# Another order of the lanes for five engines in a four-lane chain of graph layers

## The diff under test

The five strings of ORDER are replaced by others of the same length. Each engine still does the same steps, in each lane in the same order and with the same waits; what differs is how the lanes are interleaved on each engine.

```diff
--- before.py
+++ after.py
@@ -92,24 +92,24 @@
 LANE_STEPS = [(s, *step) for s in STEPS for step in STEPS[s]]
 
 ORDER = {
-    "sync": ("3012012030213123"),
-    "gpsimd": ("130021002303103000101002012211112221202321120012030233333131313022201303231201233010210002010013032213110122221112330022"
-        "333030132331111322223333"),
-    "scalar": ("000012011022100102010023002100102112103000003023121211302110022031221111121222220320303231301301133130032032202203300001"
-        "333303101000203021331122103222110111111111212223200210322201220300203002000303033010101010233200333333331321121121302331"
-        "101021122220011111120212202330030322122202000020132333000110310010333311322213112012001101331122232321203112122113221330"
-        "001222221212033013333230033332223303033001001303213030330030112013121333211111111121112032210130320202332223323012222203"
-        "203013130313033333000310031112121000121100103212031111233232221133122333223223333322222323332333"),
-    "tensor": ("000100120120112020102010213020013031020102021003013210230101021010012021011232212320322000130312130311001231020132123223"
-        "222130033133132100100320321212133312212322031313111100012230323203030202020300303030131011002010331303212213120013231021"
-        "102101120112112022132033032023210230220101203100311003003132012332122310210012301321101203211020210213212133120300012023"
-        "212122110320333310311231033203223232332312302131130031330032101013221213333323313121212121103203333002333301320222202110"
-        "10330130331003132101001201210120012310133232211321132233132233233223232323233323"),
-    "vector": ("000100211302021010012001221301120203210120032210130003023101200110020312000221303032101310010203130021120012230020123011"
-        "213320011222213002321331231031011303212220123023102112120121321123332100232302013001310120330031330202300312321323321011"
-        "303113033221120200122012301021311003220120313032130232331033020131320120101013132011322012021320330202101102221021102232"
-        "100021003210312100100123132013300333232132302321301121030320312013023031222011321310213132130310132213311301122132132332"
-        "012030231032223332313012133103021300233320103231213010321120231021300121323130312203121320123233332213321332322333223323"),
+    "sync": ("3010201122332103"),
+    "gpsimd": ("013010221103230220320000000122122211121012100012001322321111123303330033230033133311200000220020323322222221012003131122"
+        "110332123331133311131333"),
+    "scalar": ("001002010121322022010002021202002201102322321021310100300222321011221332010002332131112103010201012313101002122033000031"
+        "000001000013233323332201202020212212200122020020312210011110303330111111000011200002221212110002222110022232001123100013"
+        "101110001022321102332123100000203133310333333331330001002311331322211220332211022232303322223323311123212202332303023301"
+        "113131222002002333010001113030110323033213233333003221232333133111223222222222222333331120232120031111232322011331131121"
+        "111121330113333232233332233300010222211102200112311011303311113130331311313331133000010330333303"),
+    "tensor": ("001001002121202220102012032020120203321020101232103202301021320122310200000002013231123120210002011212021003111111112030"
+        "222323001310100013202333133220210001102132201032020202331010303033110011020130022002312111200122002021203122013002131031"
+        "031102201321303102301302020102033101333301300000102031013313212122203213020232123102132032232323213101323200223302313102"
+        "313222222233012130331103103210323232233130302321233211332131313221212223132333333310121122213003313132101213233301123011"
+        "21113022323233321302022111021221310133131123110310331013030311331310303130303303"),
+    "vector": ("000110012010023212120230202012220021311022031200122233103132033001020002023301222000210102310032000010031110111122221102"
+        "211012000102012301032202321102003010210231100222202102120033103021110330303112122023010312220211011012213311220300112201"
+        "031302200110203002212131003331033131032003313323300330020100030133303130131332101003221220312012233022113223102120233002"
+        "003223113130202032223012223102001230333230022233323312323012332221312310223321100112322202321202033313333112122321221333"
+        "123220011331311122033133122133211310131200311331322330013312111231223113303113211031133111203333133110003312333310130303"),
 }
```

## The program it belongs to

```python
# --- layer 0 (adj_preln) ---
h = jnp.maximum(_layernorm(x, axis=-1), 0.0)
x = x + _L0_gnn_ref(h, adj, ...)   # 8-head masked attention, layernorm, feed-forward of 1024, layernorm
# --- layer 1 (adj_preln) ---
h = jnp.maximum(_layernorm(x, axis=-1), 0.0)
x = x + _L1_gnn_ref(h, adj, ...)   # relu(h @ W_upd + mean over neighbours of h @ W_msg + bias)
# --- layer 2 (adj_preln) ---
h = jnp.maximum(_layernorm(x, axis=-1), 0.0)
x = x + _L2_gnn_ref(h, adj, ...)   # 4 heads, additive scores by edge type, softmax, relu, layernorm per head
# --- layer 3 (adj_preln) ---
h = jnp.maximum(_layernorm(x, axis=-1), 0.0)
x = x + _L3_gnn_ref(h, adj, ...)   # 8-head masked attention
```

## The kernel as it stood

| | |
|---|---|
| time, median of 3 runs | 585.52 us (585.09 to 614.47) |
| profiled execution, span of the slowest core | 583.5 us (cores 577.2 to 583.5 us) |
| granted TensorE clock, medians of the two dies | 0.965, 0.968 |
| TensorE busy (PE) | 522.1 us, 89% |
| TensorE weight loads (PEld) | 429.3 us, 74% |
| VectorE busy (DVE) | 441.0 us, 76% |
| ScalarE busy (ACT) | 370.4 us, 63% |
| GpSimd busy (POOL) | 185.2 us, 32% |

### One profiled run, no edit

One profiled execution on the slowest core, in us unless ns is written; L12 is line 12 of the kernel. 1 busy time (PEld: TensorE's weight loads), 2 busy tenths in 40 slices (PEclk: granted clock), 3 DMA queues, 4 the chain that ended last, 5 costly groups with the idle time before them and its releaser, 6 DMA issues.

```text
span 583.5 us, 11782 instructions; the slowest of 8 cores (577.2 to 583.5 us)
## 1 busy us (share of the span) xinstructions
PE 522.1 (89%) x4170; PEld 429.3 (74%) x4170; DVE 441.0 (76%) x1616; ACT 370.4 (63%) x1083; POOL 185.2 (32%) x171
## 2 busy tenths in 40 slices
PE   1699999999898887789899999999999877989986
PEld 1698887889676674677688887888879665767864
DVE  3749656947998899868975864857788979799652
ACT  1438974644633776597878788535764615798894
POOL 1500082612545324201700542444155343133000
PEclk9969999999999899998999999999999977699999
DMA  8920000000000000010011000100000000000001
GB/s 244 289 75 2 1 2 2 2 1 3 1 1 20 2 1 2 2 56 2 1 56 55 1 2 1 37 1 2 3 1 3 1 2 1 3 0 2 21 19 37
DMA packets 10379, 13.91 MB, mean 24 GB/s; under 512 B 960, under 2 KB 9152, under 8 KB 10176
## 3 DMA queue, kind: packets, MB, share of 16 engines
q1 hardware_dynamic: 10304, 13.03, 7.3%
HBM read 10.93 MB, written 2.10 MB: 22 GB/s over the span
## 4 chain that ended last, share of the span: by engine, by line
PE 45%; DVE 24%; issue 14%; ACT 11%; DMA 3%; POOL 2%; SPq 1%; DVEq 0%; POOLq 0%; ACTq 0%
PE bank L486 36%; PE bank L591 6%; ACT pr L451 5%; ACT pT L456 3%; DMA x<-x 3%; DVE z L764 3%; DVE st L748 2%; DVE pr L803 2%; PE bank L536 2%; DVE pr L868 2%; DVE pT L822 1%; DVE z L917 1%; PE bank L606 1%; DVE ctxT L950 1%; DVE mv L751 1%
## 5 line engine op out<-in xcount | busy, mean ns | idle before, releaser
L451 ACT ACTIVATE pr<-pr,nmax 128x256 f32<-128x256 f32 x320 | 159.1, 504 | 13.9 <-DVE nmax L868 7.5
L339 POOL TENSOR_TENSOR rstd<-var,power 128x2 f32<-128x2 f32 x48 | 36.3, 756 | 282.4 <-DVE var L753 282.3
L456 ACT ACTIVATE pT<-bank 128x512 f32<-128x512 f32 x160 | 92.5, 594 | 33.7 <-PE bank L591 33.0
L803 DVE CUSTOM_DVE_ANT_0 pr<-bank,mask 128x256 f32<-128x256 f32 x256 | 93.9, 418 | 17.1 <-PE bank L486 14.8
L591 PE MATMUL bank<-ident,pr 128*128 128x128 f32 x640 | 94.0, 281 | 10.2 <-ACT pr L451 6.6
L591 PEld LDWEIGHTS bank<-ident,pr 128*128 128x128 f32 x640 | 73.0, 143 | 23.8 <-ACT pr L451 12.3
L486 PE MATMUL bank<-qk 32*128 32x256 f32 x768 | 63.6, 300 | 2.2 <-DVE qk L795 0.6
L486 PEld LDWEIGHTS bank<-qk 32*128 32x128 f32 x768 | 51.0, 191 | 16.1 <-issue 7.0
L451 ACT ACTIVATION_READ_ACCUMULATOR pr<-pr,nmax 128x1 f32 x320 | 62.8, 196 | 0.0
L486 PE MATMUL bank<-w_s,pr 128*128 128x256 f32 x256 | 61.8, 388 | 0.1
L486 PE MATMUL bank<-pT,vp 128*32 128x256 f32 (+1 forms) x640 | 52.3, 391 | 3.4 <-ACT pT L456 3.4
(11 more groups left out here) (144 smaller groups left out, 1124.8 us busy)
## 6 DMA issues: line engine op xcount, KB each, us to landing
x<-x SPq DMA_DIRECT2D x8, 256.0 KB, 2.9
adji<-adj SPq DMA_DIRECT2D x8, 256.0 KB, 3.8
out<-x SPq DMA_DIRECT2D x8, 256.0 KB, 2.1
pT<-wqkv SPq DMA_DIRECT2D x2, 768.0 KB, 9.7
rows_s<-rows SPq DMA_DIRECT2D x1, 1408.0 KB, 12.9
pT<-w SPq DMA_DIRECT2D x1, 1024.0 KB, 17.0
w_s<-w SPq DMA_DIRECT2D x1, 1024.0 KB, 8.7
pT<-wl SPq DMA_DIRECT2D x1, 512.0 KB, 10.3
```

Source lines behind the costliest of these rows:

```text
L339: nc.gpsimd.tensor_tensor(rstd[l][:], var[l][:], power[:, 0:NT], ALU.pow).then_inc(sem(l, s, "ln_rstd"), 1)
L451: nc.scalar.activation(pr[l][:, h % GROUP, t, :], pr[l][:, h % GROUP, t, :], ACT.Exp, scale=-1.0, bias=nmax[l][:, h, t:t + 1], accum_out=r ...
L456: nc.scalar.activation(pT[l][:, h % GROUP], b[h % 2][:], ACT.Copy).then_inc(sem(l, s, "pT_ready"), 1)
L803: V.tensor_tensor_reduce(pr[l][:, h % GROUP, t, :], b[h % 2][:, t, :], mask[l][:, t, :], -QSCALE, HUGE, ALU.add, ALU.min, nmax[l][:, h, t: ...
```

## Forecast, written ahead of the run

The prediction took TensorE, busy 522.1 of 584 us, as the bound, with only idle time and low clock able to move. Sum: 585.5 - 11 (middle) - 2 (end) + 4 (misfits) = 576.5 us, range 560 to 596.

## On the chip

Change in run time: +2.5%.

With the new strings the kernel took 601.75 us (median of 4 runs, 598.03 to 616.69) against 585.52 us before: the ratio to the old strings is 1.0253, 95% interval 1.0219 to 1.0287. Measured a second time beside the old strings, the unchanged new strings took 600.03 us, ratio 1.0231 (1.0181 to 1.0281). The change costs about 2.4%, or 14 us. A few executions of either kernel were disturbed and are left out of all ratios.

A forecast was written before the change was run, and what follows sets the result against it.

The forecast's parts named there:

- 11 us of gain: TensorE at 150 to 250 and 450 to 500 us: a third of 26.6 us idle plus 7 us of clock recovered.
- The 2 us forecast for the end: Near the end, where three lanes instead of two still alternate on TensorE: about 2 us gained.
- 4 us for misfits: Whole kernel: new misfits between the strings and the real durations give some 4 us back.
- The rival named beforehand: Lane 3's later stage C on VectorE repeats the 450 to 500 us stretch: about 602 us; slower by over 2%: 0.22.
- up to 7 us of clock to win in one stretch: 450 to 500 us, TensorE 40.0 us busy at clock 0.81: the lower clock is worth up to 7 us more.

## Afterwards

### Why the prediction was wrong

The forecast was 576.5 us, 1.5% faster, in a range of 560 to 596; the kernel took 601.75 us, 2.5% slower.

**The main cause.** The new order moves TensorE's hungry stretches instead of removing them, and it leaves the stalls that VectorE has at a branch in places where TensorE depends on VectorE. Of the roughly 14 us that the new strings cost, about 8 (give or take 4) come only together with the branch of stage C. With the flag load, the branch and the fallback taken out, the old strings kept their time (ratio 0.9978 to the old kernel, 0.9939 to 1.0017), while the new strings fell from 1.0231 to 1.0072, 590.3 us against 584.4 us. Behind each of the eight taken branches VectorE gets no instruction for 2.6 to 3.4 us. This is in the program of before as well, and VectorE idles there too, 8.8 us in all against 11.6 us, but little of TensorE's time hangs on it. The page "Runtime: NRT & Kernel Launch" of the Trainium skill says, under "Instruction fetch mechanics", that a taken branch whose target is not in the window of instructions already fetched forces a DMA fetch before execution goes on. The trace agrees: 42 packets in the instruction queue with the branch and 25 without it.

**The stretches that the gain was read from.** The forecast took 11 us of gain from two stretches of the old trace, 150 to 250 us and 450 to 500 us, where TensorE idled while VectorE was nearly full. Compared at equal work (the normal durations of TensorE's steps added up, 477 us in all), this step failed. The first stretch holds the work from about 118 to 194 us, and at 250 us both orders have done the same work: each loses about 23 us in between. The new order loses 5.3 us more up to work 160 and has won it back by 194. It does win 11.8 us from work 160 to 240, but that is 203 to 306 us of the old trace, and nearly half of it lies behind the stretch that was forecast; that 11.8 is close to the forecast's 11 is luck. The second stretch was not relieved for good either. Its like came back at 500 to 550 us, with 13.0 us of idle and a granted clock of 0.83 where the old order had 10.0 us and 0.81, and from 380 us of work to 460 us the new order lost 4.0 us more than the old. The 2 us forecast for the end did come: behind work 460 the new order wins about 2 us.

**The step that failed most: 4 us for misfits.** The forecast priced everything that the new order could spoil at 4 us, with no row under it. The pieces in which the new order lost more than the old are 5.3 + 16.3 + 4.0 = 25.6 us. The largest is the middle, from 240 to 380 us of work. There the old order lost 3.4 us, with TensorE 99% busy at full clock, and the new one 19.7 us. Of the 16.3 us between them about 7 are idle time and 6 the half clock, which the old order never had there. Without the branch the new order still loses 16.9 us in this piece. What starts these waits is not shown: the new order has the stage C of graphs 4 and 6 in it where the old one has little more than graph 4's, but its first part, 300 to 350 us, has 2.0 us of idle and a clock of 0.90 without any of VectorE's stage C instructions (line L868), and the old order has 16 of them from 400 to 450 us with TensorE 49.87 us busy. A stretch that already runs without a gap can only get worse when the order is changed, and the prediction looked only at the stretches with gaps.

**The rival named beforehand** was that lane 3, held back, brings its stage C later onto the others' VectorE work, so that a stretch with idle time and a low clock comes twice, for about 602 us. It has the size, but for the most part not for its reason. Lane 3's stage C stands alone at 278 to 306 us and meets graph 5's only at 501 to 540 us, and a stretch of 10 us or more of idle at a clock near 0.8 comes once, as before. The middle's stage C is that of lanes 0 and 2. What the rival lacked was the branch: with it gone, stagger and placing of the steps together cost 5.9 us (590.3 against 584.4), not 16.

**The clock.** The forecast counted up to 7 us of clock to win in one stretch. It went the other way. Summed over TensorE's steps, as means of the eight cores, idle time rose from 44.9 to 52.3 us, the extra duration of steps in stretches at 1.2 GHz instead of 2.4 GHz rose from 17.1 to 26.4 us, and all other extra duration fell from 29.3 to 24.8 us: together 12.2 us, and the median core's span grew by 11.7. So the low clock added more than the idle time did. Two pairs of neighbouring stretches of the new order show how it begins (busy us of PE, PEld, DVE, ACT, POOL; PEclk; DMA share; GB/s):

```profile
170.00:180.00 10.00, 5.62 (x36) 3.31 (x36) 9.19 (x36) 2.66 (x8) 6.01 (x5) 0.86 0.10 28
180.00:190.00 10.00, 9.66 (x54) 8.61 (x54) 7.88 (x21) 4.91 (x11) 3.25 (x3) 0.62 0.01 3
...
330.00:340.00 10.00, 8.94 (x92) 8.37 (x91) 9.57 (x30) 5.75 (x18) 7.18 (x6) 0.89 0.01 2
340.00:350.00 10.00, 9.77 (x62) 8.95 (x61) 4.39 (x25) 5.98 (x22) 0.00 (x0) 0.60 0.00 0
```

In the first pair TensorE is idle 4.4 of 10 us, and in the next 10 us, though busy again, it has 0.62 of its clock and gets through 54 matmuls (the mix differs somewhat) where the stretch after it, at full clock, has 74 in 9.2 us busy. The page "TensorE: Matmul & The Clock Gate" of the Trainium skill describes, in "Part 1: The HAM clock gate", that the clock is halved when the array has been idle and restored by activity; in this pair the trace agrees. In the second pair a single wait of 1.06 us, at 335.6 us, came shortly ahead of 10 us at the half clock, from 337.7 us. The amount of idle time does not tell what it costs: the old order's idle time from work 160 to 200, 10.6 us in the median, came with no such extra at all, while the new order's 14.4 us from 400 to 440 came with 8.3 us of it. What decides between the two is not shown here.

**Not a few misplaced turns.** The longest new waits of TensorE, 3.9, 3.9 and 2.6 us, looked like single mistakes. With five VectorE turns moved so that the awaited steps came first, the kernel took 599.9 us, the same as without it; one 3.9 us wait became one of 4.4 us for another lane, and the other grew to 5.1 us, since ScalarE's string held the same copies behind the branch. And two sets of strings altered only locally, no lane's count on TensorE ever more than 2 turns off, took 599.5 us (from the old strings) and 610.2 us (from the new ones). So the placing of single steps alone moves the time by as much as the whole change did (2.3% from the old strings).

**What stays open.** Of the 5.9 us that remain without the branch, the traces show where they arise (13.3 us more than the old order from 240 to 380 us of work and 4.3 before 160, against 13.0 us won elsewhere), but no experiment took the stagger apart from the placing of single steps: both refits came out slower than what they started from. Nor was the branch taken out at one place at a time, so which of the eight cost the time is read from the waits and not tested.

### What to carry to other kernels

When an order of work is changed, price the stretches that now run without a gap before those that have gaps: they are what the new order can lose, and here they lost 16 us where the best of the others won 12. Look in the trace for stalls that belong to an instruction and not to a wait, such as the 3 us behind a taken branch, and ask what each order puts behind them; a run with the stall taken out tells how much of an order's loss hangs on it. The longest wait in a list is not a fault by itself where the engine it waits for is busy itself, as VectorE was here (43.7 and 40.7 of 50 us in the two stretches). And compare two orders at equal work, since the same microseconds of two traces hold different steps.

### What the runs showed of the hardware

- A taken branch on VectorE over the fallback's body of about 180 instructions stops its supply of instructions for 2.6 to 3.0 us in most cases and up to 3.4 us, on every core, with about two packets of 8 KB in the instruction queue each time. The engine idles less than that where its queue is filled: 0.4 us in one case, with 2.5 us of work queued ahead.
- Idle time does not price an order: 7.4 us more idle time came with 9.3 us more of step duration at 1.2 GHz, and 10.6 us of idle time in one stretch of work came with none.
- The same program without eight such stalls, some 22 us of VectorE's supply in all, gained 1 us with one order of the lanes and 10 us with another.
